# Three places instead of two for expert weights, and a half's tokens ranked in four groups instead of two

## The diff under test

The weights get buffers of their own, one pair for each expert of the dense layer, and the first three pairs serve the slots in turn (`s % 3`). The flags `fresh` compare a slot's expert with that of three slots earlier. Both loads for slot g + 3 are issued in slot g, after gelu and the result of slot g; at the start, all three pairs are loaded, once the dense layer has ended, before the first rows. The ring of gathered rows, which shared memory with the dense layer's second weights, has its own memory, and holds the packed first weights on their way to DRAM. From the second layer on, tokens are ranked, indexed, normalised and scattered in four groups of two pairs of tiles, each as soon as its pairs are there; the rows of round 0 keep two groups.

```diff
@@ -62,11 +62,12 @@
     NP = 2 * (L - 1)
     ROWS = E * CAP + 4 * W
     NPAIR = HT // 2
-    GROUPS = ((0, 4), (4, 8))
-    NQ = len(GROUPS)
+    PAIRS0 = ((0, 4), (4, 8))
+    PAIRS = ((0, 2), (2, 4), (4, 6), (6, 8))
     CYC = 6
     RING = 8
     EXD = 4
+    NB = 3
     W1C = 2 * F + FC
     W2C = FC * D + D
...
@@ -92,12 +93,11 @@
 
         raw = sb("raw", [P, L * E * F])
         w1_raw = raw[:].rearrange("p (l e f) -> p l e f", e=E, f=F)
-        w1_hi = sb("w1_hi", [P, E, F], fp32r)
-        w1_lo = sb("w1_lo", [P, E, F], fp32r)
+        wb1 = [sb(f"wb1_{e}", [P, W1C], fp32r) for e in range(E)]
+        wb2 = [sb(f"wb2_{e}", [P, W2C]) for e in range(E)]
+        w1_hi, w1_lo = ([t[:, k * F:(k + 1) * F] for t in wb1] for k in range(2))
         w1_gs = [sb(f"w1_g{i}", [P, F]) for i in range(2)]
-        w2 = sb("w2", [P, E, FC, D])
-        wb1 = [sb(f"wb1_{i}", [P, W1C], fp32r) for i in range(2)]
-        wb2 = [sb(f"wb2_{i}", [P, W2C]) for i in range(2)]
+        w2 = [t[:, 0:FC * D].rearrange("p (c h) -> p c h", h=D) for t in wb2]
         NB1 = L * E * FC
         COL_G, COL_B, COL_B1, COL_QKV = 0, L * E, 2 * L * E, 2 * L * E + NB1
         COL_OB = COL_QKV + 3
...
@@ -216,7 +216,8 @@
         idx = [sb(f"idx{h}", [P, 2, HT], u32) for h in range(2)]
         cw = [sb(f"cw{h}", [P, 2, HT]) for h in range(2)]
         xh = sb("xh", [P, HT, D])
-        gy = w2[:].rearrange("p e c h -> p (e c h)").rearrange("p (r k h) -> p r k h", r=RING, k=2)
+        gy = sb("gy", [P, RING, 2, D])
+        staged = [gy[:, i * RING // 2:(i + 1) * RING // 2].rearrange("p r k h -> p (r k h)") for i in range(2)]
         rT = sb("rT", [P, 2, W])
         tab = [sb(f"tab{h}", [1, NS, 4], i32) for h in range(2)]
         t_n = sb("t_n", [1, E])
...
@@ -403,14 +404,22 @@
             b = g // CYC - lag
             return b if g % CYC == i and 0 <= b < B else None
 
+        def groups(r):
+            return PAIRS if r else PAIRS0
+
         def group_of(pair_end):
-            for q, (a, z) in enumerate(GROUPS):
+            for q, (a, z) in enumerate(PAIRS):
                 if z == pair_end:
                     return q
             return None
 
         def ranked(r, q):
-            return r * NQ + q + 1
+
+            return (len(PAIRS0) + (r - 1) * len(PAIRS) if r else 0) + q + 1
+
+        def tiles(r, q):
+            a, z = groups(r)[q]
+            return slice(2 * a, 2 * z)
 
         def renewed(r, j):
             return (r - 2) * NPAIR + j + 1
...
@@ -483,21 +492,21 @@
 
             def load_wb1(s):
                 p = s // NS
-                if s >= 2:
-                    sp.wait_ge(act_gelu, 2 * s - 2)
+                if s >= NB:
+                    sp.wait_ge(act_gelu, 2 * (s - NB) + 2)
                 row, e, fresh = entries[s]
-                sp.dma_start(wb1[s % 2][:].bitcast(fp32),
+                sp.dma_start(wb1[s % NB][:].bitcast(fp32),
                              pk1_d[p // 2 * E:p // 2 * E + E][bass.ds(e, 1)].rearrange("o p f -> p (o f)"),
-                             cond=(fresh != 0)).then_inc(ld_wb1[s % 2], 16)
+                             cond=(fresh != 0)).then_inc(ld_wb1[s % NB], 16)
 
             def load_wb2(s):
                 p = s // NS
-                if s >= 2:
-                    sp.wait_ge(dve_ys, s - 1)
+                if s >= NB:
+                    sp.wait_ge(dve_ys, s - NB + 1)
                 row, e, fresh = entries[s]
-                sp.dma_start(wb2[s % 2][:],
+                sp.dma_start(wb2[s % NB][:],
                              pk2_d[p // 2 * E:p // 2 * E + E][bass.ds(e, 1)].rearrange("o p f -> p (o f)"),
-                             cond=(fresh != 0)).then_inc(ld_wb2[s % 2], 16)
+                             cond=(fresh != 0)).then_inc(ld_wb2[s % NB], 16)
 
             def load_xs(s):
                 p = s // NS
...
@@ -525,30 +534,26 @@
             for i in range(2):
                 sp.wait_ge(st_pk[i], 16 * ((L - 1) * E // 2))
             sp.wait_ge(ld_pk2, 16 * (2 * (L - 1) * E + 1))
+            sp.wait_ge(dve_y, NG * E + 2)
             for s in range(3):
                 fetch(s)
-            load_wb1(0)
-            load_wb2(0)
-            load_wb1(1)
+                load_wb1(s)
+                load_wb2(s)
             for p in range(NP):
                 g0 = p * NS
-                load_xs(g0)
-                load_xs(g0 + 1)
-                load_wb2(g0 + 1)
-                load_xs(g0 + 2)
-                load_wb1(g0 + 2)
+                for s in range(g0, g0 + 3):
+                    load_xs(s)
                 for k in range(NS):
                     g = g0 + k
                     if g + 3 < NP * NS:
                         fetch(g + 3)
                     if k > 0:
                         store_y(g - 1)
-                        if g + 1 < NP * NS:
-                            load_wb2(g + 1)
                     if k + 3 < NS:
                         load_xs(g + 3)
-                    if k + 1 < NS and g + 3 < NP * NS:
+                    if g + 3 < NP * NS:
                         load_wb1(g + 3)
+                        load_wb2(g + 3)
                     if p == NP - 1 and k in (3, 5, 7, 9):
                         store_out(NP, k - 3)
                 store_y(g0 + NS - 1)
...
@@ -685,8 +691,8 @@
                 for k in range(NS):
                     g = g0 + k
                     if p + 1 < NP:
-                        for q, (a, z) in enumerate(GROUPS):
-                            if k == z - 1 + 6:
+                        for q, (a, z) in enumerate(PAIRS):
+                            if k == z + 5:
                                 r_weigh(p + 1, q)
                     if k + 1 < NS:
                         gelu(g + 1)
...
@@ -794,14 +800,16 @@
                         in_=xh[:, t], in_offset=None).then_inc(scat[r % 2], 16)
 
             def r_deviation(r, q):
-                a, z = 2 * GROUPS[q][0], 2 * GROUPS[q][1]
+                ts = tiles(r, q)
                 pool.wait_ge(dve_rve, ranked(r, q))
-                G.tensor_tensor(r_sd[:, a:z], r_ve[:, a:z], half[:, a:z], ALU.pow).then_inc(pool_rsd, 1)
+                G.tensor_tensor(r_sd[:, ts], r_ve[:, ts], half[:, ts], ALU.pow).then_inc(pool_rsd, 1)
 
             def scatter_group(r, q):
                 pool.wait_ge(dve_idx, ranked(r, q))
-                for t in range(2 * GROUPS[q][0], 2 * GROUPS[q][1]):
+                for t in range(HT)[tiles(r, q)]:
                     scatter(r, t)
+                    if r > 0 and t == HT - 4 and r - 1 + EXD < NG:
+                        exact_root(var, 2 * (r - 1 + EXD) + 1)
 
             def gather_all(r):
                 for i in range(3):
...
@@ -810,8 +818,9 @@
                     gather(r, t)
                     if t == 3 and r - 2 + EXD < NG:
                         exact_root(norm2, 2 * (r - 2 + EXD) + 2)
-                    if r < NP and t == HT - 4:
-                        r_deviation(r, 0)
+                    for q in range(len(PAIRS)):
+                        if r < NP and t == min(tiles(r, q).stop, HT - 4) + 3 and q + 1 < len(PAIRS):
+                            r_deviation(r, q)
 
 
             for n in range(NG):
...
@@ -834,16 +843,13 @@
                 r = p + 1
                 if r >= 2:
                     gather_all(r)
-                else:
-                    r_deviation(r, 0)
                 if r < NP:
-                    r_deviation(r, 1)
-                    scatter_group(r, 0)
-                    pool.wait_ge(dve_idx, ranked(r, 1))
-                    for t in range(2 * GROUPS[1][0], HT):
-                        scatter(r, t)
-                        if t == HT - 4 and p + EXD < NG:
-                            exact_root(var, 2 * (p + EXD) + 1)
+                    if r == 1:
+                        r_deviation(r, 0)
+                    for q in range(len(PAIRS)):
+                        if r == 1 and q + 1 < len(PAIRS) or r > 1 and q == 0:
+                            r_deviation(r, q + 1 if r == 1 else len(PAIRS) - 1)
+                        scatter_group(r, q)
             gather_all(NP + 1)
 
         @block.vector
...
@@ -1123,10 +1126,11 @@
                 own.wait()
                 for t in range(first, first + n):
                     own(V.bn_aggr(r_mv[:, t], r_stats[:, t]))
-                for q in range(NQ):
-                    if first + n == tiles(q).stop:
+                for q in range(len(groups(r))):
+                    ts = tiles(r, q)
+                    if first + n == ts.stop:
                         own.wait()
-                        own(V.tensor_scalar(r_ve[:, tiles(q)], r_mv[:, tiles(q), 1], EPS, None, ALU.add), dve_rve)
+                        own(V.tensor_scalar(r_ve[:, ts], r_mv[:, ts, 1], EPS, None, ALU.add), dve_rve)
 
             def r_logits(r, ps, first, n, signal=None):
                 l = 1 + r // 2
...
@@ -1191,10 +1195,11 @@
```

(83 more changed lines are left out.)

## The computation

```python
def moe_layer(x, rw, rb, g, b, w1, b1, w2, b2):
    logits = einsum('bsh,he->bse', x, rw) + rb
    vals, idx = top_k(softmax(logits), 2)
    vals = vals / vals.sum(-1)
    xe = layernorm_core(x)[None] * g + b                     # for each expert
    h = gelu(einsum('ebsh,ehf->ebsf', xe, w1) + b1)           # H = 128, F = 512
    y = einsum('ebsf,efh->ebsh', h, w2) + b2
    return sum over the two experts of comb * (x + y)

xn = layernorm(x)
return x + attention(xn) + moe_layers(xn)                     # 4 layers, 4 experts
```

## The kernel as it stood

| | before |
|---|---|
| median of three runs | 1065.19 us (1063.03 to 1066.31) |
| profiled execution: its own time, its span | 1063.03 us, 1061.3 us |
| mean granted TensorE clock | 0.913 of full speed |
| busy share TensorE, VectorE, ScalarE, GpSimd | 81%, 65%, 41%, 41% |
| chain that ended last | TensorE 62%, VectorE 18%, issue 7%, DMA 5%, GpSimd 3% |
| hardware DMA queue of SyncE | 107.01 MB, 31.9% of 16 engines |

### Profiler output for the unedited kernel

The page is one execution under the profiler, slowest core; times in us unless marked ns, Lnnn a source line. Parts: engine busy times, 40 slices in busy tenths (PEclk is TensorE's granted clock), DMA queues, the critical chain, the costliest instruction groups (busy, mean ns, idle before and its releaser), DMA issues.

```text
span 1061.3 us, 19404 instructions
## 1 busy us (share of the span) xinstructions
PE 855.5 (81%) x6119; PEld 781.6 (74%) x6119; DVE 684.9 (65%) x2676; ACT 438.1 (41%) x1086; POOL 435.1 (41%) x464
## 2 busy tenths in 40 slices
PE   5999998879849987698878888699886998789910
PEld 2869988769739886587867887688875887678910
DVE  7837897597634666666867866478675776545312
ACT  4434553332304652544533552445542535454500
POOL 4101011610500263563646556264663726473056
PEclk8999998999869999899998998799997999989965
DMA  9993100210235243352442453324634643457322
GB/s 291 415 364 84 41 18 23 80 40 2 80 120 152 71 142 100 116 160 77 130 136 75 143 184 98 115 85 153 185 105 123 189 127 91 132 170 235 87 60 74
DMA packets 117686, 134.52 MB, mean 127 GB/s; under 512 B 14560, under 2 KB 89424, under 8 KB 117584
## 3 DMA queue, kind: packets, MB, share of 16 engines
q1 hardware_dynamic: 104056, 107.01, 31.9%
q0 software_dynamic: 12288, 25.19, 7.7%
q10 hardware_dynamic: 1240, 1.08, 0.4%
HBM read 136.49 MB, written 58.74 MB: 184 GB/s over the span
## 4 chain that ended last, share of the span: by engine, by line
PE 62%; DVE 18%; issue 7%; DMA 5%; POOL 3%; ACT 2%; SPq 1%; DVEq 0%; POOLq 0%; ACTq 0%
PE bank L1734 17%; PE bank L1609 8%; PE bank L1719 5%; PE bank L1721 4%; PE bank L1720 4%; PE bank L1786 3%; PE bank L1700 2%; DMA xs<-xs_d 2%; PE bank L1598 2%; DMA w<-ys_d,idx 2%; PE bank L1599 2%; PE bank L1600 2%; DVE rem L935 2%; POOL xs_d L791 1%; PE bank L1615 1%
## 5 line engine op out<-in xcount | busy, mean ns | idle before, releaser
L625 ACT ACTIVATE hid<-bank,wb 128x256 f32<-128x256 f32 x456 | 180.5, 474 | 286.3 <-PE bank L1721 286.2
L783 POOL DMA_INDIRECT w<-ys_d,idx x192 | 185.3, 965 | 166.0 <-DMA ys_d<-ysb 110.3
L1734 PE MATMUL bank<-wb,hid 128*128 128x128 f32 x1824 | 232.7, 282 | 7.2 <-issue 7.2
L1734 PEld LDWEIGHTS bank<-wb,hid 128*128 128x128 f32 x1824 | 223.3, 198 | 18.1 <-issue 17.0
L791 POOL DMA_INDIRECT xs_d<-xh,idx x192 | 189.6, 987 | 111.2 <-issue 52.0
L1719 PE MATMUL bank<-xT_hi,wb 128*128 128x256 f32 x456 | 146.0, 320 | 42.7 <-issue 41.3
L1721 PE MATMUL bank<-xT_lo,wb 128*128 128x256 f32 x456 | 136.4, 299 | 0.0
L1720 PE MATMUL bank<-xT_hi,wb 128*128 128x256 f32 x456 | 136.3, 299 | 0.0
L607 ACT ACTIVATE hid<-bank,bias 128x512 f32<-128x512 f32 x128 | 85.0, 688 | 117.9 <-PE bank L1600 117.8
L1236 DVE TENSOR_TENSOR xT_lo<-bank,xT_hi 128x256 fp32r<-128x256 f32 x114 | 47.3, 419 | 132.5 <-ACT xT_hi L632 115.2
L1719 PEld LDWEIGHTS bank<-xT_hi,wb 128*128 128x128 f32 x456 | 94.3, 207 | 49.2 <-issue 47.7
(11 more groups left out here) (275 smaller groups left out, 1431.5 us busy)
## 6 DMA issues: line engine op xcount, KB each, us to landing
wb<-pk_d SPq DMA_DIRECT2D x114, 514.0 KB
wb<-pk_d SPq DMA_DIRECT2D x114, 320.0 KB
xs<-xs_d SPq DMA_DIRECT2D x114, 128.0 KB
ys_d<-ysb SPq DMA_DIRECT2D x114, 128.0 KB, 1.9
xs_d<-xs SPq DMA_DIRECT2D x2, 4608.0 KB, 27.4
ys_d<-xs SPq DMA_DIRECT2D x2, 4608.0 KB, 34.8
pk_d<-wb SPq DMA_DIRECT2D x12, 512.0 KB, 3.2
raw<-in_L_ffn_w SPq DMA_DIRECT2D x4, 1024.0 KB, 7.7
```

What stands on the lines that cost most here:

```text
L625: ins = A.activation(hid[s % 2][:, f, 0:W], bank[(2 * s + i) % NH_PS][:, (f % 2) * W:(f % 2 + 1) * W], ACT.Gelu, bias=wb1[s % 2][:, 2 * F ...
L783: G.indirect_dma_start(out=gy[:, t % RING, k], out_offset=None, in_=ys_d[r % 2][:, :], in_offset=bass.IndirectOffsetOnAxis(ap=idx[r % 2][: ...
L1734: ins = T.matmul(ys_ps[:, t * D:(t + 1) * D], hid[s % 2][:, f, t * P:(t + 1) * P], wb2[s % 2][:, f * D:(f + 1) * D], start=(f == 0), stop= ...
```

## Expected

From about 304 us on, TensorE was taken to set the pace (62% of the chain its own work). Gain 41 - 10 - 7 - 10 = 14 us gave 1051 us, 8 times in 10 within 1028 to 1078.

## On the chip

Change in run time: +1.6%.

The changed kernel takes 1080.81 us (median of 4 runs, 1077.22 to 1087.08) against 1064.43 us before: ratio 1.0159, 95% interval 1.0105 to 1.0213. It is slower by 16 us. The profiled execution took 1078.83 us, against 1063.03 us.

The account below looks back on a forecast made before the run.

Parts of the forecast that it names:

- The step that failed: Idle TensorE ahead of the first and second products, read as waits for weights: nearly all 41 us to go.
- Phase changes: At five phase changes, the next phase's weight loads stand ahead of its first rows: 2.0 us each, 10 us lost.
- Start: Ahead of the first phase, 1,154 KB more weights stand before the first rows: 7 us more wait.
- VectorE: Two more rankings in each of five rounds: 30 us more VectorE work, a third of it, 10 us, on the path.
- The way to slower that was named: All 30 us of VectorE work on the path, half the weight waits becoming row waits: 1092 us; chance of slower 0.27.
- the costs that the sum already held: Losses set against the gain: 10 us at phase changes, 7 us ahead of the first phase, 10 us of VectorE work.

Follow-up runs that it names:

- the three places alone: The change without its grouping (three places for weights, tokens ranked in two groups of eight) against the kernel before: 1086.77 us against 1063.58 us, ratio 1.0217.

## Looking back

### Why the prediction was wrong

The forecast was 1051 us, 14 us faster; the kernel takes 1080.81 us against 1064.43 us.

**The main cause.** Two things made the result. The wait that the third place was to remove was not a wait for weights, so nothing was gained; and the weights of each phase's third slot now stand in SyncE's queue ahead of that phase's first rows, for which TensorE waits. With only these loads moved behind the first three row loads, and the same number of bytes moved, the changed kernel took 1067.62 us instead of 1080.81 us, 1.0024 of the kernel before (interval 0.9998 to 1.0050). A phase change is the stretch from the last result of one phase to the first product of the next. The five of them grew from 27.3 to 35.6 us in sum and came back to 27.1 us with these loads behind the rows. Every kernel profiled with two places had 27.3 to 27.9 us there, every one with three places and the loads ahead of the rows 35.6 to 36.8 us. The Trainium skill says on its page "DMA: Bandwidth & Descriptors", section "Queues, rings and completion order", that descriptors of one queue are consumed in ring order on each DMA engine; the traces fit this, with 2.1 to 2.4 us for a phase's first rows to land ahead of the weights and 3.0 to 3.3 us behind 320 KB of them.

**The step that failed: what TensorE was waiting for.** The prediction took 41.3 us of idle time ahead of the first product, and 7.2 us ahead of the second, both listed without a releaser, for waits for weights, set 7 us aside for the six phase starts, and booked the remaining 41 us (34 + 7) as the gain. The gain was nothing: 40.9 us and 8.0 us remain in the changed kernel. With no weights read again inside a phase at all, the kernel before kept 41.9 us and 7.2 us of idle time and took 1060.29 us in one run, which lies within its spread (1058.67 to 1070.32 us). The wait ahead of the first product is for VectorE's split of the rows into hi and lo parts: each of the 21 pieces over 0.5 us ends 0.10 us after that split, and in the longest, 3.77 us, no DMA engine moved a byte while VectorE was busy for 3.35 of 3.70 us. With the split set ahead of the ranking in VectorE's order, the idle time fell to 26.2 us (and the kernel got 1.1% slower: TensorE's wait for the attention's probabilities grew from 10.4 to 21.3 us). What the wait of 7.2 us ahead of the second product is for stays open; it is not for reloaded weights. The prediction named the split as the owner of 1.24 us at each phase start, and it owns the rest as well. The ends of the waits and the idle DMA engines stood in the trace of before: a wait with no named releaser was given the cause that the change promised to remove.

**Phase changes: right, in part by luck.** 2.0 us for each of five changes, 10 us, was predicted from rows that landed in 4.41 instead of 2.37 us behind a weight load; 8.3 us was measured, 1.7 us each. Slower landing, the reason given, was about 1.0 us of that; in the change read closely the other 0.7 us is that the rows are issued later, since SyncE issues one more load after the last result. That was not in the forecast.

**Start: right in kind, too large.** 7 us were predicted for 1,154 KB more ahead of the first rows; the wait grew from 14.3 to 16.0 us, by 1.7 us. The first of these loads was issued 1 us earlier than before (303.0 against 304.1 us); the rows were issued 2.6 us later (309.04 against 306.47 us), but then landed in 4.58 instead of 5.21 us. The forecast priced the bytes as slower landing, at a rate from one 320 KB load in the middle of a phase; here about 1.6 of the 2.6 MB of weights (260 GB/s over 6.04 us, an estimate from the trace) had moved before the rows were issued.

**VectorE: right in size, little on the path.** 30 us more work were predicted, 25.3 us came. Of these 10 us were put on the path; with the ranking in four groups alone the kernel took 1069.09 us against 1063.58 us (ratio 1.0030, interval 0.9996 to 1.0064), which does not tell 5 us from none. In the whole change the five phases with ranking (all but the last) were 2.1 us shorter in sum.

**Not foreseen: reloads in the last phase.** The prediction counted more loads in a phase, from 8 to 12 (measured: 20 more pairs in six phases), but priced only those ahead of the first rows; the others it put at nothing, without a reason. The last phase has no ranking and little attention, so its slots are short (3.3 us over the last nine before), and it was 7.8 us longer, 90.0 against 82.2 us. With three places nine of its slots in a row read weights anew (with two places it was six, in pairs), and three row loads among them took 4.3 to 5.3 us to land. With no reload inside phases it took 82.1 us. Of the 7.8 us, 4.7 us are waiting; 3.1 us are TensorE's work at a lower mean granted clock (0.93 against 0.96), and whether the waits brought the clock down is not shown. The last phase was shorter, 84.9 us, when only the third slot's weights were moved behind the rows, but also with the three places alone, 85.3 us; in both TensorE's work took 76.8 to 77.6 us and not 79.7 us. So the three kernels with these reloads took 84.9 to 90.0 us there and those without the added ones 80.7 to 82.7 us, each from one profile; how much each load carries is not shown.

**The way to slower that was named** was another: it let all of VectorE's added work fall on the path. The slower time came instead from the costs that the sum already held, with nothing set against them. The weights' part alone, at 1086.77 us, came out above the whole change; its five phases with ranking were 10 us longer than the changed kernel's, with TensorE's work at 521.0 against 509.4 us and a lower granted clock (0.900 against 0.912 over the profiled execution). What lowered the clock is not shown.

### What to carry to other kernels

A wait without a named releaser has to be given an owner before a gain is booked on it: look at which instruction ends just ahead of it, and at whether the suspected resource was busy in it at all. One more buffer for prefetching only helps if arrival was the wait, and it moves loads earlier in a queue that others share; put what is needed next ahead of what is fetched for later. When copies of shared data rotate through n places, each change of data costs n loads instead of n - 1, and that is paid where the steps are shortest.

### What the runs showed of the hardware

A small transfer suffers by its place in the queue and not only by the load on the DMA engines. SyncE's queue used 36.6% of the engines' time in the changed kernel and 37.0% with the third slot's weights behind the rows; the same 128 KB of rows took 3.0 to 3.3 us to land in the one, behind 320 KB, and 2.2 to 2.4 us in the other, ahead of them.

VectorE's small operations cost the same for half the elements (162 against 166 ns for 4 and 8 elements in a partition), so twice as many groups cost nearly twice the time. The exceptions are the two larger ones, which had a quarter of the elements left (592 to 255 ns and 420 to 220 ns, from 256 to 64 elements read).
